# Zero fills from SBUF in three stages, maxima's rows straight to the ring, values behind queries, context loads on ScalarE's queue

### What is the reference?

```python
# layer 0, inside its ffn
q = (src @ Wq).reshape(Bb, Tt, H, DH).transpose(0, 2, 1, 3)
k = (src @ Wk_c @ Wk).reshape(Bb, Tt, H, DH).transpose(0, 2, 1, 3)
v = (src @ Wv_c @ Wv).reshape(Bb, Tt, H, DH).transpose(0, 2, 1, 3)
...
attn = jnp.einsum('bhqd,bhkd->bhqk', q, k) / np.sqrt(DH).astype(np.float32)
attn = jax.nn.softmax(attn, axis=-1)
sa = jnp.einsum('bhqk,bhkd->bhqd', attn, v)
# layers 1 and 3
xq, xk, xv = (proj(q, wq), proj(k, wk), proj(v, wv))
scores = jnp.einsum('bhqd,bhkd->bhqk', xq, xk) / math.sqrt(HD)
probs = jax.nn.softmax(scores.astype(jnp.float32), axis=-1).astype(xq.dtype)
out = jnp.einsum('bhqk,bhkd->bhqd', probs, xv)
```

### What does the change do?

1. Fills: zeros come from a new SBUF tile instead of rows of x in DRAM. 10 MB go in the channel attention, 8 MB in a0's projecting (1 MB for each batch), 10 MB in a0's attending in pieces of 512 rows (0.5 MB) for 20 steps; x is kept in 8 pieces of 0.5 MB in the 8 steps behind.
2. Maxima: four DMAs from SBUF into the ring's rows take the place of one to DRAM, a wait and two back.
3. a0: values are made between queries and keys, and copied before the turned x.
4. a1, a3: the context's loads from the third on are issued by ScalarE.
5. The wait for the stores of q and k moves from the end of projecting into attending, on SyncE and ScalarE; VectorE no longer waits for GpSimd's constants; TensorE waits for the cleared output bank only before its first use.

```diff
+            nc.gpsimd.memset(g.zeros[:], 0.0).then_inc(s_none, 1)
...
+def fill_rows(eng, g, p, at, size):
+    into = g.d_rows[p][at:at + size].rearrange("(p e r) d -> p e (r d)", p=P, r=2)
+    eng.dma_start(into, g.zeros[:].unsqueeze(1).broadcast_to(list(into.shape))).then_inc(g.s_filled, 16)
...
 # channel_attention, scalar
                 nc.scalar.copy(ctxT[:], pT[:]).then_inc(s.ctxTc, 1)
+                for at in range(0, ROWS_OF_PART[1], 2048):
+                    fill_rows(act, g, 1, at, 2048)
 # projecting_heads, sync
-                    load_ctx(0)
+                    for n in range(2):
+                        sp.dma_start(kvT[:, n], batch_of(g.d_ctxT, n)).then_inc(came[n], 16)
                 for n in range(B):
-                    if not self_attn and n + 1 < B:
-                        load_ctx(n + 1)
...
-                for name in "qk":
-                    for u in range(2):
-                        sp.wait_ge(wrote[name][u], NW * B // 2)
 # projecting_heads, tensor
                     queries(n)
-                    if self_attn and n + 1 < B:
-                        turn_x(n + 1)
+                    if self_attn:
+                        values(n)
+                        if n + 1 < B:
+                            turn_x(n + 1)
                     keys(n)
-                    if not self_attn and n + 1 < B:
-                        turn_x(n + 1)
-                    values(n)
+                    if not self_attn:
+                        if n + 1 < B:
+                            turn_x(n + 1)
+                        values(n)
 # projecting_heads, scalar
                     if self_attn:
+                        fill_rows(act, g, 0 if n < 6 else 2, 1024 * (n % 6), 1024)
...
+                        turned_v(n)
                         if n + 1 < B:
                             turned_x(n + 1)
+                    if not self_attn and 0 < n < B - 1:
+                        act.wait_ge(s.v, n)
+                        act.dma_start(kvT[:, (n + 1) % 2], batch_of(g.d_ctxT, n + 1)).then_inc(came[(n + 1) % 2], 16)
 # projecting_heads, vector
-                dve.wait_ge(s.const, 3)
 # attending, sync
-                    wait(sp, mr[u], 32 * (n // 2))
-                    sp.dma_start(d_max[u], mTb[:, u]).then_inc(mw[u], 16)
-                    sp.wait_ge(mw[u], 16 * (n // 2) + 16)
-                    for c in range(2):
-                        rows = a.qr[c * HALF + KR:c * HALF + KM, n % RING]
-                        sp.dma_start(rows, d_max[u].rearrange("(r l c) t -> c r l t", l=2, c=2)[c]).then_inc(mr[u], 16)
-
+                    for h in range(4):
+                        at = h % 2 * HALF
+                        sp.dma_start(a.qr[at + KR:at + KM, n % RING, h // 2], mTb[3 * h:3 * h + 3, u]).then_inc(mr[u], 16)
+                for one in a.wrote:
+                    sp.wait_ge(one, NW * B // 2)
 # attending, scalar
+                for one in a.wrote:
+                    act.wait_ge(one, NW * B // 2)
...
-                        if self_attn and kt == 2 and step < g.fills:
-                            act.dma_start(fills[step][0], fills[step][1]).then_inc(g.s_filled, 16)
+                        if self_attn and kt == 2 and step < 8:
+                            fill_rows(act, g, 2, 2048 + 512 * step, 512)
+                        elif self_attn and kt == 2 and step < 20:
+                            fill_rows(act, g, 3, 512 * (step - 8), 512)
+                        elif self_attn and kt == 2 and step < 28:
+                            act.dma_start(batch(g.d_x, step - 20), batch(g.x, step - 20)).then_inc(g.s_filled, 16)
```

More of the change, by code:

```diff
@@ L143, in prepare @@
 def prepare(nc, g, sem):
-    s_x, s_gate, s_zero, s_one, s_tanh = (sem("prep_" + n) for n in ("x", "gate", "zero", "one", "tanh"))
+    s_x, s_gate, s_zero, s_one, s_tanh, s_none = (sem("prep_" + n) for n in ("x", "gate", "zero", "one", "tanh", "none"))
     with nc.Block() as block:
@@ L164, in _ @@
                                     pattern=[[-1, P]], channel_multiplier=1).then_inc(s_one, 1)
+            nc.gpsimd.memset(g.zeros[:], 0.0).then_inc(s_none, 1)
+            pool.wait_ge(s_none, 1)
         @block.scalar
@@ L414 @@
 KR = 2 * DH
+NW = 16 * 3
 KM = KR + 3
@@ L483, in projecting_heads @@
     wrote = {"q": (s.wq0, s.wq1), "k": (s.wk0, s.wk1)}
+    a.wrote = s.wq0, s.wq1, s.wk0, s.wk1
     came = (s.kv0, s.kv1)
     HC = 64
-    NW = 16 * 3
     def wait(eng, semaphore, value):
@@ L494, in projecting_heads @@
         sb, ps = allocators(nc, ctx)
+        qp, kp = sb(tag + "_qp", [P, 2, 3, NC, S], BF16), sb(tag + "_kp", [P, 2, 3, NC, S], BF16)
         Wq, xnT = sb(tag + "_Wq", [P, NC, NC, P]), sb(tag + "_xnT", [P, NC, S])
@@ L508, in projecting_heads @@
         qf, kf = sb(tag + "_qf", [P, NC, S]), sb(tag + "_kf", [P, NC, S])
-        qp, kp = sb(tag + "_qp", [P, 2, 3, NC, S], BF16), sb(tag + "_kp", [P, 2, 3, NC, S], BF16)
         pX, pC, pQ, pK = (ps(f"{tag}_p{n}", [P, NC, S]) for n in "XCQK")
@@ L530, in _ @@
                     sp.dma_start(dst, src).then_inc(s.load, 16)
-                def load_ctx(n):
-                    wait(sp, s.v, n - 1)
-                    sp.dma_start(kvT[:, n % 2], batch_of(g.d_ctxT, n)).then_inc(came[n % 2], 16)
                 if not self_attn:
-                    load_ctx(0)
+                    for n in range(2):
+                        sp.dma_start(kvT[:, n], batch_of(g.d_ctxT, n)).then_inc(came[n], 16)
                 for n in range(B):
-                    if not self_attn and n + 1 < B:
-                        load_ctx(n + 1)
                     for name, parts, ready, order in (("q", qp, s.qd, Q_ORDER), ("k", kp, s.kd, K_ORDER)):
@@ L630, in values @@
                 def values(n):
-                    if not self_attn:
+                    if self_attn:
+                        pe.wait_ge(s.cTc, n + 1)
+                    else:
                         wait(pe, s.vc, n)
@@ L706, in _ @@
                         turned_x(n + 1)
-                    if not biased:
+                    if causal:
                         turned_v(n)
@@ L816, in attending @@
     self_attn, causal, biased = kind == "self", kind == "causal", kind == "biased"
-    names = ("zero", "S", "used_dve", "used_act", "dve", "pool", "mm", "mw0", "mw1", "mr0", "mr1", "ST", "exp", "pv", "oev", "stats")
+    names = ("zero", "S", "used_dve", "used_act", "dve", "pool", "mm", "mr0", "mr1", "ST", "exp", "pv", "oev", "stats")
     Sems = namedtuple("Sems", names)
     s = Sems(*(sem(f"{tag}m_{n}") for n in names))
-    mw, mr = (s.mw0, s.mw1), (s.mr0, s.mr1)
+    mr = (s.mr0, s.mr1)
     NU = 4 * NT
@@ L867, in attending @@
         sb, ps = allocators(nc, ctx)
-        nm, nr = sb(tag + "_nm", [P, 2, NT, 4]), sb(tag + "_nr", [P, NT, 4])
-        mm, mTb = sb(tag + "_mm", [P, 2, NT, 3, 4], BF16), sb(tag + "_mTb", [12, 2, S], BF16)
         Pb = sb(tag + "_P", [P, 2, 4, S])
         Osb, rd = sb(tag + "_Osb", [P, 2, HG, S]), sb(tag + "_rd", [P, NT, NH])
+        nm, nr = sb(tag + "_nm", [P, 2, NT, 4]), sb(tag + "_nr", [P, NT, 4])
+        mm, mTb = sb(tag + "_mm", [P, 2, NT, 4, 3], BF16), sb(tag + "_mTb", [12, 2, S], BF16)
         On, onT = sb(tag + "_On", [P, NT, D]), sb(tag + "_onT", [P, NC, S])
         pST, pR, pO = ps(tag + "_pST", [P, 2, 2, S]), ps(tag + "_pR", [P, BANKS, S]), ps(tag + "_pO", [P, S])
-        d_max = nc.dram_tensor(f"{tag}_dm", (2, 12, S), BF16, kind="Internal").ap()
         def bank(unit):
             return pR[:, place[unit] % BANKS]
[L879 to L882, removed]
         with nc.Block() as block:
@@ L912, in _ @@
                     m = mm[:, n % 2]
[L913 to L916, removed]
+                    go(nc.gpsimd.tensor_copy(m[:, :, :, 0], nm[:, n % 2]))
+                    go(nc.gpsimd.tensor_tensor(nr[:], nm[:, n % 2], m[:, :, :, 0], ALU.subtract))
+                    go(nc.gpsimd.tensor_copy(m[:, :, :, 1], nr[:]))
+                    nc.gpsimd.tensor_tensor(m[:, :, :, 2], nr[:], m[:, :, :, 1], ALU.subtract).then_inc(s.mm, 1)
                     pool.wait_ge(s.mm, n + 1)
@@ L920, in _ @@
             def _(pe):
-                pe.wait_ge(s.zero, 1)
                 def take(unit):
@@ L962, in turn_maxima @@
                     for t in range(NT):
-                        last = nc.tensor.matmul(o[0:12, t * P:(t + 1) * P], mm[:, n % 2, t].rearrange("p r h -> p (r h)"),
+                        last = nc.tensor.matmul(o[0:12, t * P:(t + 1) * P], mm[:, n % 2, t].rearrange("p h r -> p (h r)"),
                                                 g.identb[:], start=True, stop=True)
@@ L986, in half_step @@
                         if kt == 0 and pair == 0:
-                            pe.wait_ge(mr[n % 2], 32 * (n // 2) + 32)
+                            pe.wait_ge(mr[n % 2], 64 * (n // 2) + 64)
                         wait(pe, s.exp, 2 * (n * NT + kt) + pair - 1)
@@ L1010, in values @@
                     lo = kt * P if causal else 0
+                    if k == 0:
```

(6 more changed lines are left out.)

### What does the profiler show before the change?

One profiled execution on the slowest core, in us unless ns is written; L12 is line 12 of the kernel. 1 busy time (PEld: TensorE's weight loads), 2 busy tenths in 40 slices (PEclk: granted clock), 3 DMA queues, 4 the chain that ended last, 5 costly groups with the idle time before them and its releaser, 6 DMA issues. The chain is left out here.

```text
span 4061.3 us, 60303 instructions
## 1 busy us (share of the span) xinstructions
PE 3353.1 (83%) x21162; PEld 2138.6 (53%) x21162; DVE 2270.5 (56%) x5445; ACT 1498.4 (37%) x2154; POOL 797.6 (20%) x1084
## 2 busy tenths in 40 slices
PE   5676899979999858999489578759977999957994
PEld 5432223358887735565456344448864333326883
DVE  6666678833124355776511277764336888854334
ACT  0133567722223224665111122213323577733441
POOL 0100000002023310000066300013350000016637
PEclk9887899989999978999599889879998899977997
DMA  3144632112345343332434300013445133225776
GB/s 114 41 123 153 204 117 66 43 76 97 101 161 191 109 117 114 76 82 51 166 67 89 71 16 11 11 71 115 146 137 158 62 67 69 60 78 164 247 208 197
DMA packets 267407, 431.02 MB, mean 106 GB/s; under 512 B 45718, under 2 KB 205782, under 8 KB 264918
## 3 DMA queue, kind: packets, MB, share of 16 engines
q1 hardware_dynamic: 178262, 254.23, 21.9%
q0 software_dynamic: 38912, 92.32, 8.1%
q10 hardware_dynamic: 49952, 80.75, 5.8%
HBM read 269.74 MB, written 186.78 MB: 112 GB/s over the span
## 5 line engine op out<-in xcount | busy, mean ns | idle before, releaser
L1112 DVE TENSOR_REDUCE a_nm<-a_pR 128x1 f32<-128x512 f32 (+3 forms) x1536 | 873.0, 618 | 168.5 <-PE a_pR L949 115.1
L1069 ACT ACTIVATE a_P<-a_pST 128x1024 f32<-128x1024 f32 (+3 forms) x768 | 693.8, 917 | 388.8 <-PE a_pST L976 260.9
L949 PE MATMUL a_pR<-a_kl,a_ql 64*128 64x512 bf16 (+3 forms) x1536 | 549.5, 377 | 37.2 <-DVE a_pO L1101 29.4
L970 PE MATMUL a_pST<-a_ql,a_kl 64*128 64x512 bf16 (+3 forms) x1536 | 426.6, 366 | 45.7 <-DMA a_qr<-a_dm 43.9
L976 PE MATMUL a_pST<-a_qr,a_kr 35*128 35x512 bf16 (+3 forms) x1536 | 420.6, 362 | 0.0
L949 PEld LDWEIGHTS a_pR<-a_kl,a_ql 64*128 64x128 bf16 x1536 | 145.0, 95 | 448.8 <-DVE a_nm L1112 234.8
L1015 PE MATMUL a_pO<-a_P,a_V 128*17 128x512 f32 (+3 forms) x3072 | 371.2, 556 | 1.4 <-ACT a_P L1069 1.3
L913 POOL CAST a_mm<-a_nm 128x16 bf16<-128x16 f32 x96 | 18.8, 196 | 1510.7 <-issue 1017.4
L2651 PE MATMUL m0s_pY<-m0s_W,m0s_hT 128*128 x768 | 177.3, 385 | 0.2 <-issue 0.2
L2110 PE MATMUL m3s_pH<-m3s_W,m3s_xTs 128*128 x704 | 172.8, 389 | 1.7 <-issue 1.6
L976 PEld LDWEIGHTS a_pST<-a_qr,a_kr 35*128 35x128 bf16 x1536 | 140.9, 97 | 58.7 <-issue 5.6
(11 more groups left out here) (541 smaller groups left out, 6621.2 us busy)
## 6 DMA issues: line engine op xcount, KB each, us to landing
a_ql<-a_dq SPq DMA_DIRECT2D x192, 128.0 KB, 3.2
m0s_rows<-expert_rows SPq DMA_DIRECT2D x48, 512.0 KB, 4.1
m3s_rows<-expert_rows SPq DMA_DIRECT2D x88, 256.0 KB, 3.3
expert_y<-m3s_ysb ACTq DMA_DIRECT2D x88, 256.0 KB, 3.6
a_dq<-a_qp SPq DMA_DIRECT2D x72, 256.0 KB, 5.2
a_dk<-a_kp SPq DMA_DIRECT2D x72, 256.0 KB, 2.7
a_kl<-a_dk SPq DMA_DIRECT2D x96, 128.0 KB, 3.3
a_kl<-a_dk SPq DMA_DIRECT2D x192, 64.0 KB, 3.3
```

The source lines that it names most:

```text
L949: last = nc.tensor.matmul(o[:, 0:keys], a.ql[own_rows(j), slot, j // 2, t * P:(t + 1) * P], a.kl[own_rows(j), slot, j // 2, 0:keys], start ...
L970: nc.tensor.matmul(pST[:, pair, j, lo:S], a.kl[own_rows(j), n % RING, pair, kt * P:(kt + 1) * P], a.ql[own_rows(j), n % RING, pair, lo:S], ...
L1069: nc.scalar.activation(Pb[:, k % 2, 2 * pair:2 * pair + 2, lo:S], pST[:, pair, :, lo:S], ACT.Exp, scale=float(DH) ** -0.5).then_inc(s.exp, 1)
L1112: nc.vector.tensor_reduce(nm[:, step % 2, t, j:j + 1], bank(unit)[:, 0:keys], AX.X, ALU.max, negate=True).then_inc(s.used_dve, 1)
```

### How long did it take before?

| | |
|---|---|
| median of 3 runs | 4065.87 us (4058.84 to 4065.91) |
| the profiled execution | 4063.03 us, span 4061.3 us |
| PE, share of the span | 83% |
| DVE, ACT, POOL | 56%, 37%, 20% |
| mean TensorE clock granted | 0.894 of full speed |
| DMA | 431.02 MB, mean 106 GB/s |
| a0: projecting, attending | about 149 to 341 us, 341 to 835 us |
| a1: projecting, attending | about 1438 to 1579 us, 1579 to 1930 us |
| a3: projecting, attending | about 3036 to 3179 us, 3179 to 3600 us |

### What happened to the run time?

New time over old: 0.962, so faster.

The changed kernel takes 3910.73 us (3908.63 to 3913.17, 4 runs) beside 4065.89 us of the kernel before on the same chip (4058.84 to 4070.32): ratio 0.962, 95% interval [0.9603, 0.9637], 155 us less. The forecast of 3922 us lies 11 us above.

A forecast was written before the change was run, and what follows sets the result against it. It took TensorE as the limit in attending, and in projecting a loop of TensorE, ScalarE and VectorE waiting for one another. Terms 60 + 32 + 30 + 9 + 18 + 3 - 8 = 144 us saved gave 3922 us, range 3885 to 3970.

The forecast's parts named there:

- a0's attending: Attending of a0: with 0.5 MB fills a step from SBUF and one trip it comes close to a3's, 60 us saved.
- a0's projecting loop: Projecting of a0: values ahead of keys end TensorE's 36.5 us wait for the values' copy, 32 us saved.
- The start of the attentions: VectorE's 13.51 us standing for GpSimd's memsets, partly taken over by the weights' loads: 10 us saved in each of three attentions, 30 in all.
- The context's loads: Projecting of a1 and a3: waits for the context, 11.7 us in a1 and about as much in a3, give 18 us.
- The barrier: The barrier that waited for stores, 4.37 us of VectorE's idle time: 3 us saved each, 9 in all.
- The maxima in a1 on the direct path: Attending of a1: the maxima's rows give 3 us.
- The channel attention: 10 MB of fills there can hold ScalarE before its first exponential and make small loads land later: 8 us lost.

### Why the forecast of 144 us came close to the measured 155, and which step failed

The main cause of the gain is the new fills: with the old fills put back alone the kernel took 3964.6 us instead of 3910.7, and a0's attending 499.6 us instead of 439.9. Second is the order of a0's values: put back alone it made a0's projecting 39.2 us longer. The projecting of a1 and a3 gave 43 us more, the maxima's direct path about 15. Point by point:

**a0's attending, forecast 60 us, measured 67.9.** The forecast read it right from the comparison with a3's attending: the same work at a higher clock and without waits. It named two causes, fills of 3 MB a step and two trips over DRAM. The fills carried almost all: with them back and one trip TensorE still waited 39.2 us for the maxima's rows, before 40.9; with two trips and the new fills it waited 4.3 us and the stage was 7.3 us longer. A rival was that the source counted, DRAM instead of SBUF. In pieces of 0.5 MB it made no difference (440.2 and 439.9 us); in pieces of 3 MB SBUF cost 27 us and DRAM 60. So the small amount in one step is what let the rows through; whether 3 MB a step in small pieces would have done it as well, no run shows. The rest of the stage's loss was busy time at a lower clock: with the old fills back TensorE's busy time over the same steps was 420.3 us instead of 399.5, at a granted clock of 0.82 instead of 0.97 in the first 155 us of them.

**a0's projecting loop, forecast 32 us, measured 39.2.** The forecast said that with values ahead of keys TensorE would no longer wait for their copy. The mechanism was right: put back alone, the old order brought the same 36.5 us of waits. TensorE's clock in the stage rose from 0.83 (155 to 330 us before) to 0.92 (160 to 305 us after), but its busy time did not fall (123.8 and 124.4 us).

**The start of the attentions, forecast 30 us, measured 7: the step that failed.** The forecast said that VectorE stood 13.51 us for GpSimd's memsets and that without the wait everything would start some 10 us sooner. VectorE did start at once, but its small TENSOR_SCALARs ran until a memset on GpSimd ended (4.47 and 5.02 us instead of 0.17), so that the first normalise began 14.2, 14.8 and 14.2 us behind the stage's first memset, before 16.7, 17.0 and 16.7. The semaphore had only stood ahead of a second wait, for which the forecast had no term. At this place the old profile couldn't show it, because VectorE stood still until the memsets were done. But the same hold stood elsewhere in that profile, in the channel attention, where VectorE normalises beside GpSimd's copies (first line: shortest, median and longest in ns):

```profile
L343 DVE TENSOR_SCALAR ca_xn<-x_all,ca_mean,ca_rstd x32: 399/403/930, 32.2 to 118.1; 128x256 f32 x24, 128x256 f32<-128x256 f32 x8
...
67.58 1.04 POOL L259 COPY ca_ctx<-ca_ctx_all 128x1024 f32 x1 [14.27 <-PE ca_pG L288]
...
67.84 1.90 DVE L343 TENSOR_SCALAR ca_xn<-x_all,ca_mean,ca_rstd 128x256 f32 x4
```

Five of the 32 took 0.92 to 0.93 us instead of 0.40, each begun within such a copy. With the memsets moved behind the first normalise the projecting stages took 7.1, 7.4 and 8.0 us less and the kernel 3890.6 us instead of 3910.7. The Trainium skill, "SBUF — State Buffer", section "Who interferes with whom", says that VectorE and GpSimd share a pair of SBUF ports under an exclusive lock, and that `tensor_scalar` can need it while a two-input operation doesn't contend with a GpSimd operation that only writes. The trace agrees: a TENSOR_TENSOR of the same size took 0.16 us within a memset, and BATCH_NORM_STATS2 ran at its usual 0.4 us.

**The context's loads, forecast 18 us, measured about 34: a mis-sized term.** The forecast said that TensorE's waits for the context, 11.7 us in a1 and about as much in a3, would go, and gave 18 us for them. Projecting of a1 and a3 became 20.8 and 22.6 us shorter; less 2.2 and 2.5 for the start and 2.3 each for the barrier, 16 and 18 us are left for the loads. No run put them back alone, so this is a difference of stages. The waits, 11.7 and 12.3 us, did go. The clock rose too, from 0.89 to 0.97 and 0.96, and TensorE's busy time over the same matmuls fell by 6 and 7 us (99.3 to 93.1 and 101.2 to 93.8). The keys' matmuls right behind the four long ones of these waits had taken 5.2 to 6.7 us, in other batches 3.6.

**The barrier, forecast 9 us, measured 7 to 9.5.** The stores' wait no longer stands between the blocks. VectorE's idle time at the start of attending fell from 4.37 to 2.04 us, three times; TensorE's wait there, 29.4 us in the three attentions, fell to 19.9, and it no longer waits for the cleared bank.

**The maxima in a1 on the direct path, forecast 3 us, measured 5 to 7.** a1's attending became 5.4 us shorter, and 6.8 longer with the rows over DRAM again.

**The channel attention, forecast 8 us lost, measured 7 to 8.** The forecast gave two reasons: ScalarE held by issuing the fills, and small loads landing late. The size was right, and of the reasons the second. The small constants landed late: VectorE waited 15.88 us for the last of them, before 7.93. ScalarE was not held: its fills were issued by 53.0 us and its first exponential was due at 55.8. With constants in time it would have been, since before the change that exponential began at 47.95.

So the total came within 11 us partly by luck: one term was too large by 23 us and four others too small by 33 in sum.

### What carries over to other kernels?

Bulk DMA that nobody waits for still sets when the small DMA lands that everybody waits for: give each step only as much as ends within the slack of the next small one, and start no large piece while constants are still to load. When a wait is taken away, ask what the engine will then run at the same time as: two engines that don't overlap at one place show no contention there, so look for the same pair elsewhere in the old profile. A wait that TensorE loses can be worth more than its length where the granted clock is below full, as in the projecting of a1 and a3 (34 us for waits of 24) and a0's attending, but not in a0's projecting (39 for 36.5); compare the busy time of the same matmuls in a stage that has no waits.

### What did the runs show of the hardware?

- A small DMA issued on one engine's queue behind a bulk DMA on another's came late, and later beside a bulk from DRAM in large packets than beside one from SBUF in small ones. Beside a fill of 2.5 MB from DRAM (64 packets of 40 KB, 1.5 to 2.5 us each) three of twelve 1 KB packets of rows moved 5.3 to 5.6 us after the fill's issue and nine at 8.9 to 9.1 us, when it ended; beside one from SBUF (1280 packets of 2 KB, mostly 0.09 us each) they moved in threes from 4.8, 6.0, 7.2 and 8.2 us. The last constants of the channel attention came 31 us after their issue behind 10 MB from DRAM in packets of 64 KB (39.35 to 70.56 us; the fills' last packet had ended at 68.77), and 6 us behind 10 MB from SBUF (43.01 to 49.34), 16 us ahead of the end of the fills' last packet (65.35). The Trainium skill, "DMA: Bandwidth & Descriptors", section "Queues, rings and completion order", says that a DMA engine takes turns between queues packet by packet. The traces agree as far as they go: rows and constants moved between the packets of a fill and not only behind it. They don't name the DMA engine of a packet, so single turns can't be followed.
- The same bytes block the issuing engine differently: five fills of 2 MB from SBUF, in pieces of 2 KB, kept ScalarE's queue issuing for 18.95 us, five from DRAM 3.55 us.
- Where GpSimd held up VectorE, it showed as a long busy instruction and not as idle time: 4.47 us for 128x4 numbers, under a memset of 5.21 us, and 0.93 us instead of 0.40 for 128x256, beside a copy of 1.04 us.
